# A two-layer graph network in one program: node logits on VectorE, the products G spread thinner, a shallower pipeline and a merged last block

## The edit

The node logit is no longer a column of M: node_w is loaded spread over all partitions (`NW`), and DVE makes 32 dot products of h0 with it (`node_logit`), 6 ahead of the loop and 13 each in turns 0 and 1. The products are done three in each of turns 0 to 3 and one per turn after that, with one PSUM bank for the result. The scores move to tile i-2, softmax to i-3, weighted sum to i-4, add to i-5; the loop has T + 6 turns. The search moves ahead within the turn, on PE right behind to_edges, on DVE between the scores. ACT's first distance comes after two squares, no longer after four. In layer 1 the own rows are added by DVE, rows2 is made one tile earlier and ahead of `yd`, and PE takes turn1 and convolved ahead of gathered_sum. The flag is reduced by a matmul in turns T+2 to T+4 and `partition_all_reduce` is gone; both paths share one block, without POOL's drain.

```diff
-GW = D + 1
-EARLY = 2
-PER_I = 8
+FIRST, THREE = 3, 4
         def late(i):
-            a = EARLY + PER_I * i
-            return range(a, min(a + PER_I, T)) if i >= 0 else range(0)
+            if i < THREE:
+                return range(FIRST * i, FIRST * i + FIRST)
+            t = i - THREE + FIRST * THREE
+            return range(t, min(t + 1, T))
...
-                        sp.dma_start(MZ[:, :, D:GW], node_w.rearrange("(c p) o -> p c o", p=P)).then_inc(in_n, 16)
+                    sp.dma_start(NW[:], node_w.rearrange("n o -> o n").broadcast_to([P, D])).then_inc(in_n, 16)
...
-            g.wait_ge(end_d, 7)
-            g.partition_all_reduce(zs[:, 7:8], zs[:, 6:7], P, RMAX).then_inc(end_p, 1)
...
+            def node_logit(t):
+                h0.wait(v, t)
+                if t >= 2:
+                    logit.wait(v, t - 2)
+                logit.by(V.tensor_tensor_reduce(out=prod[:, t % 2], in0=G[:, t, :], in1=NW[:], scale=1.0, scalar=0.0,
+                                                op0=ALU.mult, op1=ALU.add, accum_out=NL[:, t:t + 1]))
...
+            decode(0)
+            positions(0)
+            top(2)
+            rows_matrix(0)
+            clear(2)
+            rest(2)
+            for t in range(6):
+                node_logit(t)
...
-            for i in range(T + 7):
-                f, u, w, c, z = i + LEAD < T, i < T, 0 <= i - 3 < T, 0 <= i - 4 < T, 0 <= i - 6 < T
+            for i in range(T + 6):
+                f, u, w, c, z = i + LEAD < T, i < T, 0 <= i - 2 < T, 0 <= i - 3 < T, 0 <= i - 5 < T
...
                 if w:
-                    direct_score(i - 3, 3)
+                    direct_score(i - 2, 3)
+                if f:
+                    top(i + LEAD)
+                if w:
+                    direct_score(i - 2, 4)
+                if f:
+                    clear(i + LEAD)
+                if w:
+                    edge_score(i - 2)
...
                 if f:
                     rest(i + LEAD)
+                if z:
+                    attended(i - 5)
+                if c:
+                    inverse(i - 3)
+                    edge_weight(i - 3)
...
+                if i + 1 < T:
+                    rows_matrix(i + 1)
...
+                if i % 4 == 0 and 0 <= i // 4 - 1 < NGRP:
+                    add_bias(i // 4 - 1)
...
                 if f and (i + LEAD) % BATCH == BATCH - 1:
                     decode((i + LEAD) // BATCH)
+                if i < 2:
+                    for t in range(6 + 13 * i, 19 + 13 * i):
+                        node_logit(t)
...
+                if i == T + 2:
+                    flag_rows()
+                if i == T + 4:
+                    flag_all()
...
             for t in range(T + 3):
-                if t + AHEAD < T:
-                    rows2(t + AHEAD)
...
+                    own2.by(V.tensor_tensor(YD[:, t % 2, :], G[:, t, 0:D], HJF[:, t % DRING * K2, :], ALU.add))
...
                 if t + 1 < T:
                     edges2(t + 1)
+                if t + AHEAD + 1 < T:
+                    rows2(t + AHEAD + 1)
...
# ScalarE
+            squares_next(2)
+            distance(0)
+            squares_next(1)
...
# TensorE, order of the turn
+                if i < T:
+                    to_edges(i)
+                for t in late(i)[0:2]:
+                    turn0(t)
+                if i + LEAD < T:
+                    codes(i + LEAD)
+                if 0 <= i - 2 < T:
+                    g_edges(i - 2)
+                if 0 <= i - 3 < T and i < T:
+                    to_weights(i - 3)
...
+                if 0 <= i - 5 < T:
+                    attended(i - 5)
+                for t in late(i):
+                    product0(t)
+                    if t + 2 in late(i):
+                        turn0(t + 2)
+                if 0 <= i - 4 < T:
+                    weighted(i - 4)
...
+                if 0 <= i - 2 < T:
+                    by_row(i - 2)
...
-                MM(bY[t % 2][:, 0:D], ident[:], G[:, t, 0:D], start=True, stop=False)
...
             for t in range(T + 2):
                 if t + AHEAD < T:
                     to_edges2(t + AHEAD)
-                if t < T:
-                    gathered_sum(t)
                 if 0 <= t - 1 < T:
                     turn1(t - 1)
                 if 0 <= t - 2 < T:
                     convolved(t - 2)
+                if t < T:
+                    gathered_sum(t)
...
-    with nc.sbuf_tensor("flag", [P, 1], I32) as flag:
+        block = ctx.enter_context(nc.Block(no_gpsimd_drain=True))
+        edge_path(nc, block, signals, flagged, flag, x, adj, w0, bias, node_w, edge_w, w1, out, table0, table1)
+        general_path(nc, block, flagged, flag, x, adj, w0, bias, node_w, edge_w, w1, out, table1[0:N, :])
```

More of the change, by code:

```diff
@@ L84, in wait, with edge_path @@
         eng.wait_ge(self.sem, t * self.per + (self.per if k is None else k))
-def edge_path(nc, flag, x, adj, w0, bias, node_w, edge_w, w1, out, table0, table1):
+def edge_path(nc, block, signals, flagged, flag, x, adj, w0, bias, node_w, edge_w, w1, out, table0, table1):
     adj_t = adj.rearrange("(t p) n -> t p n", p=P)
@@ L731, in _ @@
[L731 to L747 removed]
+                        diagonal(i - 3, k)
@@ L748, in _ @@
+                for t in late(i)[2:3]:
+                    keep_ht(t)
                 if f:
                     rest(i + LEAD)
+                if z:
[3 more added lines that the diff above has]
+                    edge_weight(i - 3)
+                if z:
+                    stats1(i - 5)
+                if c:
+                    weighted_matrix(i - 3)
+                for t in late(i)[3:4]:
+                    keep_ht(t)
                 if i + 1 < T:
@@ L751, in _ @@
                     rows_matrix(i + 1)
+                if z:
+                    means1(i - 5)
+                for t in late(i)[4:]:
+                    keep_ht(t)
+                for n, (_, b) in enumerate(GROUPS):
+                    if b == i - 4:
+                        norm_a(n)
+                if i % 4 == 0 and 0 <= i // 4 - 1 < NGRP:
+                    add_bias(i // 4 - 1)
+                if 0 <= i - T - 1 < AHEAD:
+                    rows2(i - T - 1)
+                for n, (_, b) in enumerate(GROUPS):
+                    if b == i - (5 if b < T else 4):
+                        norm_b(n)
@@ new lines, in _ @@
+            for i in range(T + 6):
+                squares_next(1)
+                if 0 <= i - 3 < T:
+                    exponent(i - 3)
+                    for k in range(ADIAG):
+                        diagonal(i - 3, k)
+                if i < THREE:
+                    g_keep(late(i)[0])
+                node_exp(i)
+                squares_next(2 if 4 <= i < 7 else 1)
+                if i + 1 < T:
+                    distance(i + 1)
+                for t in late(i)[1 if i < THREE else 0:]:
+                    g_keep(t)
+                if 0 <= i - 4 < T:
+                    keep_z(i - 4)
@@ L1060, in _ @@
                 codes(n)
[L1061 to L1067 removed]
+            prefixes(0)
+            for i in range(T + 6):
                 if i < T:
@@ L1161, in link, with general_path @@
         eng.wait_ge(self.sem, self.at(turn, self.n))
-def general_path(nc, flag, x, adj, w0, bias, node_w, edge_w, w1, out, table):
+def general_path(nc, block, flagged, flag, x, adj, w0, bias, node_w, edge_w, w1, out, table):
     adj_t = adj.rearrange("(t p) n -> t p n", p=P)
```

382 lines of the change are left out of this document (174 added, 208 removed).

## What the kernel has to compute

```python
def _L0_gnn_ref(x, adj, weight, bias, node_w, edge_w):
    node_att = softmax(x @ node_w, axis=0)        # one logit per node
    h = x @ edge_w
    e = where(adj > 0, h @ h.T, NEG_BIG)
    combined_att = node_att * softmax(e, axis=1)
    return adj * combined_att @ (x @ weight) + bias

def _L1_gnn_ref(H_in, A, W):
    A_ = A + eye(N)
    d = rsqrt(A_.sum(axis=1))
    return relu(((A_ * d[:, None] * d[None, :]) @ H_in) @ W)

h = maximum(_layernorm(x), 0.0)
x = x + _L0_gnn_ref(h, adj, ...)
h = maximum(_layernorm(x), 0.0)
x = x + _L1_gnn_ref(h, adj, L1_gnn_W)
```

## Where the time went without the edit

| what | us |
|---|---|
| median of 3 runs (lowest, highest) | 745.87 (741.02, 753.41) |
| the profiled execution, its own time | 738.04 |
| its span, first to last instruction | 736.3 |
| start to `to_edges` of turn 0 | 48.4 |
| turns 0 to 4 of layer 0 | 79.0 |
| turns 5 to 31 (start of `to_edges` of turn 5 to that of turn 31) | 298.4 |
| turn 31 to the first gather of layer 1 | 47.6 |
| first gather of layer 1 to the last output add | 253.4 |
| last output add to the end | 9.5 |

### One profiled run, no edit

One profiled execution on the slowest core, in us unless ns is written; L12 is line 12 of the kernel. 1 busy time (PEld: TensorE's weight loads), 2 busy tenths in 40 slices (PEclk: granted clock), 3 DMA queues, 4 the chain that ended last, 5 costly groups with the idle time before them and its releaser, 6 DMA issues.

```text
span 736.3 us, 9790 instructions
## 1 busy us (share of the span) xinstructions
PE 509.3 (69%) x2630; PEld 424.7 (58%) x2630; DVE 414.5 (56%) x2162; ACT 299.1 (41%) x566; POOL 345.2 (47%) x347
## 2 busy tenths in 40 slices
PE   2467777777778787777776589356676565776783
PEld 1256555765767675666675479344555454665662
DVE  4845466675765785667675577443333453454542
ACT  5784347455457464585563335301111111111111
POOL 0015323564556464564554630275455557456650
PEclk9979877897888797989797878657777898688887
DMA  9997435674775675687631311232222234233331
GB/s 279 409 385 284 146 141 170 248 281 160 270 246 206 234 273 186 242 276 258 200 134 45 114 30 58 78 103 85 78 87 84 83 92 115 71 93 97 104 101 45
DMA packets 39085, 121.26 MB, mean 165 GB/s; under 512 B 7700, under 2 KB 25566, under 8 KB 34932
## 3 DMA queue, kind: packets, MB, share of 16 engines
q1 hardware_dynamic: 18772, 80.62, 29.9%
q0 software_dynamic: 16080, 35.80, 16.8%
q10 hardware_dynamic: 4176, 4.19, 1.6%
HBM read 116.13 MB, written 12.58 MB: 175 GB/s over the span
## 4 chain that ended last, share of the span: by engine, by line
PE 42%; DVE 21%; another core or an unknown queue 15%; issue 12%; ACT 7%; DMA 1%; POOL 0%; DVEq 0%; ACTq 0%; POOLq 0%
PE z L1046 9%; PE lists L1115 4%; PE code L989 4%; PE code L1007 4%; PE g_rows L1115 3%; PE o L979 2%; DVE prod L480 2%; PE by_row L979 2%; PE o L1056 2%; PE g_rows L1022 2%; PE lists L1016 2%; DVE C L393 2%; ACT A L838 2%; PE lists L1110 2%
## 5 line engine op out<-in xcount | busy, mean ns | idle before, releaser
L330 POOL DMA_INDIRECT HJ<-h_rows,NBR x192 | 200.3, 1043 | 225.6 <-DVE NBR L467 133.4
L339 POOL DMA_INDIRECT HJ<-h_rows,NBR x96 | 93.8, 977 | 66.2 <-DMA h_rows<-G 37.3
L819 ACT ACTIVATE junk<-A 128x2048 bf16<-128x2048 f32 x64 | 122.0, 1906 | 1.0
L1046 PEld LDWEIGHTS z<-DG,HJ 128*128 128x128 f32 x768 | 119.6, 242 | 3.8
L1046 PE MATMUL z<-DG,HJ 128*128 128x128 f32 x768 | 117.6, 324 | 0.0
L1007 PE MATMUL code<-LST,A 128*128 128x42 f32 x216 | 40.0, 344 | 81.2 <-DVE A L656 64.9
L1007 PEld LDWEIGHTS code<-LST,A 128*128 128x128 f32 x216 | 36.1, 249 | 92.8 <-DVE A L656 74.8
L989 PE MATMUL code<-A,POW 128*128 128x256 bf16 x512 | 74.0, 293 | 16.4 <-issue 16.3
L345 POOL DMA_INDIRECT HJ<-h_rows,A x47 | 49.1, 1044 | 72.0 <-DVE A L671 61.4
L989 PEld LDWEIGHTS code<-A,POW 128*128 128x128 bf16 x512 | 48.8, 101 | 35.1 <-issue 22.0
L480 DVE CUSTOM_DVE_ANT_0 prod<-G,HJ 128x256 f32<-128x256 f32 x160 | 66.2, 418 | 0.0
(11 more groups left out here) (189 smaller groups left out, 1043.6 us busy)
## 6 DMA issues: line engine op xcount, KB each, us to landing
A<-in_adj_dram SPq DMA_DIRECT2D x32, 2048.0 KB
HJ<-h_rows,NBR POOLq DMA_INDIRECT x288
X<-in_x_dram SPq DMA_DIRECT2D x4, 1024.0 KB, 11.0
h_rows<-G SPq DMA_DIRECT2D x4, 1024.0 KB, 7.6
out_dram<-junk SPq DMA_DIRECT2D x32, 128.0 KB
h_rows<-G ACTq DMA_DIRECT2D x3, 1024.0 KB
h_rows<-G ACTq DMA_DIRECT2D x1, 768.0 KB
HJ<-h_rows,A POOLq DMA_INDIRECT x47, 3.1
```

The lines of the kernel that those rows point to most:

```text
L330: g.indirect_dma_start(out=HJ[:, t % SLOTS, c, :], out_offset=None, in_=table0, in_offset=bass.IndirectOffsetOnAxis(ap=NBR[:, t, c:c + 1], ...
L339: g.indirect_dma_start(out=HJF[:, t % DRING * K2 + k, :], out_offset=None, in_=table1, in_offset=bass.IndirectOffsetOnAxis(ap=NBR[:, t, k: ...
L819: checked.by(S_.activation(junk[:], A[:, t % ABUF, j * (N // 2):(j + 1) * (N // 2)], ACT.Square, accum_out=SQ[:, t, j:j + 1]))
L1046: mm = MM(bZ[:, d * P:(d + 1) * P], HJ[:, t % SLOTS, c, d * P:(d + 1) * P], DG[:, t % 2, c, :], start=c == 0, stop=c == CH - 1)
```

## A guess before measuring

It took the long stretches to be bound by engines waiting for each other in turn, none full. From 738.0 us it took 4, 20, 28, 7, 42 and 5.5, giving 631.5, raised to 635; range 598 to 693.

## On the chip

Faster: a run takes 6.3% less time than it did.

The changed kernel takes 694.01 us (median of 4, 691.48 to 699.26); the kernel before, run beside it, 743.44 (737.81 to 753.41). The ratio is 0.937 (95% interval 0.927 to 0.947): faster, by 47 us in the two profiled executions (738.04 to 691.48), where the forecast was 106. 694 lies 1 us outside the range given, and within 1 us of rival 3; that is luck, as of rival 3's terms only those for layer 1 and the end came out near what it says. On the four chips that the experiments ran on, the kernel before took from 702 (one run) to 744, so ratios are taken on one chip only.

A forecast was written before the change was run, and what follows sets the result against it.

The forecast's parts named there:

- rival 3: Whole kernel: cut waits come back as longer ones; turns keep 11.05 us, tiles save 10 in all: 695 us; chance 0.14.
- The search at the end of the turn makes the two engines alternate: Turns 5 to 31: PE and DVE wait in turn; moving the search gives turns of 10.0 us, 28 saved.
- Layer 1, "I take 6.3, PE at the lower level": Layer 1: tiles fall from 7.9 to 6.3 us with PE at its lower clock, 42 us saved.
- Turns 0 to 4, 20 saved: First turns: fewer products on PE make DVE the longer one; 79.0 us become 59, 20 saved.
- Turn 31 to the first gather, 7 saved: Between the layers: seven turns become six and the last roots come a turn earlier, 7 us saved.
- Start, 4 saved: Before the first list: two squares move behind the first distance, 4 us saved; POOL's wait before its first IOTA stays.
- End, 5.5 saved: After the last add: reduction, drain and barrier go, 5.5 us saved (3 to 7).
- The ports: DVE's two-input adds beside POOL's gathers: could cost 13 us in layer 1; by the trace row, nearly nothing.
- Rival 4: Turns 5 to 31 and layer 1: PE alone binds at 1.2 GHz, slower, 781 us; chance 0.05.

The follow-up runs named there:

- e1: The changed kernel with layer 0's gathers left out from tile 6 on, so scores use old rows: 640.13 us.
- e5: The kernel before with gathers left out in layer 0 from tile 6 on and in layer 1 once the rings are filled: 636.11 us.
- e2: The changed kernel with layer 1's gathers left out once its rings are filled: 605.52 us.
- e6: The changed kernel with layer 0's gathers replaced by plain copies of as many rows, issued by SP: 620.33 us.
- e10: The changed kernel with POOL issuing plain copies of consecutive rows in layer 0 instead of gathers by index: 621.98 us.
- e9: The changed kernel run again without an edit, as a control: 692.21 us, ratio 0.936 to the kernel before.
- e14: The changed kernel with an unused reduction over partitions on POOL after its last gather: 696.30 us.
- e11: The changed kernel with POOL starting a tile's five direct gathers at its list, waiting for the index only before the sixth: 672.04 us, ratio 0.915 to the kernel before.
- e13: The kernel before with POOL starting a tile's five direct gathers at its list, the sixth waiting for its index: 735.25 us against 718.78, ratio 1.036.

## Review

### Why the prediction was wrong, point by point

The direction and the mechanics were right: R's wait, the reduction, the drain and the barrier are gone. The size failed in three terms with one cause, and in smaller ones beside it.

*"The search at the end of the turn makes the two engines alternate"*: true of the turns of 8.95, and not what made the mean turn. The step that failed is taking a good turn for the loop and the clock for the rest ("if it no longer falls back while waiting, 8.9. I take 10.0"): the "waits of several us that the trace gives no releaser for" stand in the text, and got no term in the sum. e1 has the 8.9 almost exactly (9.0), but only without gathers, and e5 has 8.64 in the old order. What made 11 of it was the held reports, 1.2 us beyond a train of 7.7 us in each second turn, and the clock was in part their result (0.88 with gathers, 0.93 and 0.97 without them). The term was 28 and measured 13; with 26 turns instead of 27 its own 10.0 would have meant 38, so the miss is larger than the table says. Rival 3 said this, in the words "the waits that go aren't the bound", and got 0.14 because "turns of 8.95 exist". That reason doesn't bear: the kernel before's turns run from 8.8 to 15.3 us, and a mean of 11.5 has turns of 8.95 in it.

*Layer 1, "I take 6.3, PE at the lower level"*: the term of 42 measured 13. The order did what the step says, more than it says: 4.85 us per tile without gathers, 73 us under the old order without them (e5), and 3.75 between two tiles of the changed kernel itself. With gathers a tile takes 7.5. It was neither of the two bounds that I had: PE's clock hardly moved, and POOL's pace is 5.7, so some 1.8 us per tile lie beyond it, an estimate (7.5 less 5.7). That held reports cost them is argued, not shown, since e2 takes holds and pace away together. Rival 3's price for a tile (only the own-row product, 10 us in all) was nearest.

*Turns 0 to 4, 20 saved*: 5. DVE's work came out below what I counted (41.8, where I had 51). PE's fell by 16 and not by 30, since the shallower pipeline brings a first weighted sum, 24 matmuls, into the stretch and the clock there is 0.76 instead of 0.83; so PE (43.6) and not DVE has more to do. Two waits took the place of the work saved: PE stands 12.65 us in turn 0 for an adj tile, because codes now stand ahead of the products, and turn 4 takes 18.7 us, which is 10.7 in e6 and e10, so gathers by index again. I had priced the adj tile only for the start ("which needs a third adj tile landed"), not for turn 0, where the fourth is asked for.

*Turn 31 to the first gather, 7 saved*: 0.4. The turn that was dropped is gone, but two waits without releaser stand in the chain there (start, length, what), 12 us that the kernel before had as 1.0 in the same stage:

```profile
397.47 5.33 another core or an unknown queue
...
405.26 6.58 another core or an unknown queue
```

They don't cost all of it: without gathers by index ahead of it (e1, e6, e10) the stage takes 43.3 to 44.0, so these cost 3 to 4 us of the 7, and e9, the same kernel, has 2.2 us of such waits in a stage of 48.4. Where the rest went is open.

*Start, 4 saved*: 10.0. "The 8.32 us that POOL stands before its first IOTA I leave: the IOTAs stay" was wrong. The IOTAs stay, but the wait goes with the reduction (e14): 5.9 us, and the squares' 4 beside it. It helped little, as e14's turn 0 shows.

*End, 5.5 saved*: 5.2, by the steps given: the last add ends at 685.4, the span at 689.7.

*The ports.* The sum went by the row, and the row held: POOL's direct gathers of layer 1 last 981 ns, against 977 in the earlier trace rows, with an own-row add more per tile:

```profile
L344 POOL DMA_INDIRECT HJ<-h_rows,NBR x96 | 94.2, 981 | 61.2 <-DMA h_rows<-G 32.2 <-issue 29.0
```

By the Trainium skill (SBUF — State Buffer, "Who interferes with whom") two-input VectorE work and GpSimd's reads exclude each other; if a gather's reading of its index is such a read, that would have made these gathers longer, and here they were not. The same section's table gives TensorE no shared port, and its single rule says that only the shared pair causes contention. What gathers do to PE's reports is therefore not of the kind that it covers.

*Rival 4* (PE as the one bound at 1.2 GHz) did not come about: the clock rose in turns 5 to 30, from 0.84 to 0.88.

What stays open: why a gather by index holds PE's reports, and why it lets some through. The profile models the ends of matmuls, so it doesn't say whether the instruction's end or only its signal is late. Nor is it known why the kernel before varies from 702 to 744 between chips; which reports fall into a train would be one reason, and no run tested it.

### What to carry to other kernels

A share of the chain that the profile can't place is a bound like any other until a run has shown what it is: look at what the waiting instructions have in common (here: all read PE's result) and at what another engine was doing when they were let go (here: POOL, about 1.2 us past its last gather by index). Where gathers run beside a tight loop, find out which of the matmuls that the loop hangs on end inside a train, and try to start the train earlier (e11, 20 us below e9 on the same chip); measure it per order, since the same edit made the old one slower (e13). A mean turn is made of its kinds of turns: list them before taking the shortest for what the loop can do.

### What the runs showed of the hardware that was not expected

- While POOL works through gathers by index, engines that wait for PE often go on late: 1.1 to 1.3 us after the train's end in the turns shown (e13 and the changed kernel), 11 us after the matmul's own end in one of layer 1's long trains. Of 161 signals in trains 58 were late and 53 prompt. Plain copies, by SP or POOL, have no such effect (8.6 and 8.7 us per turn against 11.0, all 229 signals prompt); halving bytes or rows changes nothing (10.9).
- With POOL's reduction at the very end of the path that runs, POOL stands for 8.42 us ahead of its first IOTA; without it 0.40 us (e14 and the changed kernel, whose skipped path keeps two such reductions). The 6.50 us ahead of the reduction itself come on top.
